# GpSimd's addition of two products in a state-space stage: the start condition without the wait for the values v

## The chip, the cores and the metric

The kernel runs on one core of one Trainium2 chip. The metric is the device time in microseconds, as the median of several executions. The engines are TensorE (PE in the profile, its weight loads PEld), VectorE (DVE), ScalarE (ACT), GpSimd (POOL) and SyncE (SP), which only issues DMAs here. Each engine works through its own instructions in order, and the engines wait for one another through semaphores.

## What is computed

The reference is a small transformer tower over 64 sequences of 128 tokens and 1024 channels. Its first part makes a state-space kernel for each of the 128 tokens and 64 channels of x, and that is all that the change touches:

```python
dt = jnp.exp(log_dt)
A = -jnp.exp(inv_A_real) + 1j * A_imag
dtA = A * dt[:, None]
Cc = Bc[None, :, :] * Cc
Cc = Cc * (jnp.exp(dtA) - 1.0) / A
V = jnp.exp(dtA[:, :, None] * ell)                  # ell = 0 .. 1023
K = 2.0 * jnp.einsum('chn,hnl->chl', Cc, V).real    # 64 x 128 x 1024
```

After it follow, for all 64 sequences, a layer norm, an attention with 32 heads, a second layer norm and a dense layer with low-rank experts, each with its residual.

## The kernel before

The program has three blocks with a barrier of all engines between them: `token_kernel` (the first stage, some 246 us), `prepare_weights` (to about 320 us) and `tower` (the rest, 64 pipelined turns).

`token_kernel` works through the 128 tokens in NCH = 16 chunks of CH = 8. The 1024 positions are cut into four parts of 256 (L1 = 4, L0 = 256). For chunk k, "z" are the coefficients (complex values of x times a table by token and part) and "v" are decaying sines and cosines over the 256 positions. TensorE multiplies z and v. Nearly all buffers have two halves, for even and odd chunks (r = ch % 2, nxt = 1 - r).

- VectorE, in `body(ch)`, in this order: a copy of the tables of chunk ch+1 (L405); the angles `u` of chunk ch+1 (L408), their whole turns `k` (L411), their fractions (L413); the two halves of `v` of chunk ch (L419, L420, which posts `s_v`); the products `z` and `z2` of chunk ch+1 out of `ct1` and `ct2` in PSUM (L428, L429, which posts `s_z12`); a maximum over a slice of the weights (L435). Ahead of L428 it waits until TensorE has finished with the same half of z (`s_kp`, the matmuls of chunk ch-1) and until GpSimd's addition of chunk ch-1 is done (`s_z`).
- GpSimd, in `body(ch)`: the addition `z = z + z2` of chunk ch over 2048 columns (L253, posts `s_z`), and then `swap(ch + 3)`, two products of 256 columns each which put a turned copy of x into `xs` (L240). `swap` waits for the DMA of x and for `s_ct`.
- TensorE: transposes of x and xs into ct1 and ct2 (`turn_c`, L463), for chunk ch+2; then 32 matmuls of chunk ch (L481), which wait for `s_z` and `s_v` of that chunk and for ScalarE to empty the four PSUM banks.
- ScalarE: the decay (L301) and the sine (L307) that v is made of, one chunk ahead, and eight copies per chunk from PSUM to `kout` (L292).
- SyncE: loads of x (L192) and of a part of the weights (L206), and the stores of `kout` (L213).

z of chunk k is thus made in `body(k-1)` and v of chunk k in `body(k)`. Between the two lie L435 and L405 to L413 for the next chunk.

Of the kernel before, what the change touches and what calls it, by code (L numbers as in the profile page):

```python
# [72 lines left out]
def token_kernel(nc, sem, x, log_dt, b_re_im, inv_a, a_imag, const, ident, w, tok_h):  # L73
# [3 lines left out]
    with ExitStack() as ctx:  # L77
# [68 lines left out]
        s_v = sem("v_ready")  # L146
# [10 lines left out]
        def chunks(eng, body):  # L157

            body(-1, 1)
            body(0, 0)  # L160
            body(1, 1)
            with eng.Fori(1, NCH // 2 - 2) as pair:
                body(pair * 2, 0)
                body(pair * 2 + 1, 1)
            for ch in range(NCH - 4, NCH):
                body(ch, ch % 2)

        def exists(ch):
            return not isinstance(ch, int) or 0 <= ch < NCH
# [61 lines left out]
        @block.gpsimd  # L231
        def _(pool):
            def swap(ch, r):

                pool.wait_ge(s_xin[r], (ch - r) * 16 + 32)
                if exists(ch - 2):

                    pool.wait_ge(s_ct, ch - 1)
                for a in range(2):
                    ins = nc.gpsimd.tensor_tensor(xs[:, r, :, :, a], xc[:, r, :, :, 1 - a],  # L240
                                                  const[:, C_ONE:C_ONE + 1].unsqueeze(1).to_broadcast([P, CH // 2, NS]), ALU.mult)
                ins.then_inc(s_swap, 1)

            def body(ch, r):
                if not exists(ch):
                    pool.wait_ge(s_tabin, 96)
                    swap(0, 0)
                    swap(1, 1)
                else:

                    pool.wait_ge(s_z12, ch + 1)
                    pool.wait_ge(s_v, ch + 1)
                    nc.gpsimd.tensor_tensor(z[:, r], z[:, r], z2[:, r], ALU.add).then_inc(s_z, 1)  # L253
                if exists(ch + 3):
                    swap(ch + 3, 1 - r)

            chunks(pool, body)

            pool.wait_ge(w["s_mx"], 1)
            nc.gpsimd.partition_all_reduce(w["mxa"][:, 0:1], w["mx"][:, 0:1], P,  # L260
                                           bass.bass_isa.ReduceOp.max).then_inc(w["s_all"], 1)
# [1368 lines left out]
```

## Time and profile before

| what | value |
|---|---|
| median of 3 executions | 3069.84 us (3069.07 to 3070.4) |
| the profiled execution | 3072.73 us |
| its span, first to last instruction | 3070.9 us |
| mean granted TensorE clock | 0.97 |
| busy share PE / DVE / ACT / POOL | 93% / 80% / 62% / 64% |
| first stage, until the next block's first instruction | 245.7 us |

The busy shares are averages over three blocks. The first stage is a twelfth of the span, and what bounds it has to be read from its own stretch. A timeline row gives the start, the duration, the engine, the line, the operation with its output and inputs, how many instructions were merged, and in brackets how long the engine had been idle before and who released it. Starts of neighbouring VectorE instructions lie up to 0.1 us closer than their durations say, as they overlap a little.

### The profile page before, as it was taken

What the parts mean: (1) busy time and instruction counts of PE and PEld (TensorE: products, weight loads), DVE (VectorE), ACT (ScalarE), POOL (GpSimd) and SP (SyncE); (2) the same over time, 40 slices, a digit from 0 to 9 for tenths busy, and PEclk for the clock granted to TensorE, in tenths of its full rate; (3) what the DMA queues carried; (4) which work ended last, traced back from release to release, by engine and by line L of the source; (5) the groups of instructions that cost most, each with busy time, mean ns of one, the idle gap of its engine ahead of it and who ended that gap; (6) DMA issues with size and microseconds to landing.
All of it is one profiled execution on the core that took longest, in us unless ns stands there. A gap on an engine that the chain in (4) does not pass through costs nothing.

```text
span 3070.9 us, 61939 instructions
## 1 busy us (share of the span) xinstructions
PE 2848.9 (93%) x16986; PEld 1413.5 (46%) x16986; DVE 2452.0 (80%) x8675; ACT 1899.1 (62%) x5933; POOL 1965.6 (64%) x1722
## 2 busy tenths in 40 slices
PE   4777579999999999999999999999999999999986
PEld 3655234444444444444444444444444444444432
DVE  7886468888888888888888888888888888888872
ACT  5774366566666666666666666666666666666651
POOL 2440167677766777777667776766677677677762
PEclk9887789999999999999999999999999999999988
DMA  6875276766676666666666666666666666666751
GB/s 182 205 195 131 55 138 148 140 148 145 147 148 149 148 145 146 146 145 146 151 148 144 147 145 149 145 151 144 146 145 148 148 143 151 146 149 143 144 119 52
DMA packets 1252624, 442.59 MB, mean 144 GB/s; under 512 B 1200049, under 2 KB 1208497, under 8 KB 1252417
## 3 DMA queue, kind: packets, MB, share of 16 engines
q1 hardware_dynamic: 1252416, 440.69, 65.2%
q14 instruction: 183, 1.49, 0.1%
q8 instruction: 25, 0.41, 0.1%
HBM read 88.22 MB, written 67.11 MB: 51 GB/s over the span
## 4 chain that ended last, share of the span: by engine, by line
PE 29%; DVE 21%; issue 16%; POOL 13%; ACT 8%; DMA 2%; DVEq 1%; ACTq 0%; POOLq 0%; SPq 0%
PE bank_b L1446 14%; PE bank_a L1446 11%; DVE heads L1267 6%; ACT probs L1088 6%; DVE probs L1213 6%; POOL p_hl L1013 4%; POOL probs L1009 4%; POOL rope_a L1019 2%; DVE share L1222 2%; POOL xy_hl L1028 2%; PE score L1417 1%; DVE r L1295 1%; DVE r L1302 1%; DVE zs L1375 1%; PE pv L1435 1%
## 5 line engine op out<-in xcount | busy, mean ns | idle before, releaser
L1088 ACT ACTIVATE probs<-probs,negmax 128x128 f32<-128x128 f32 x2048 | 789.7, 387 | 265.7 <-DVE negmax L1213 265.7
L1013 POOL TENSOR_TENSOR p_hl<-probs,p_hl 128x512 f16<-128x512 f32 x512 | 615.2, 1202 | 346.9 <-ACT p_hl L1097 344.8
L1009 POOL TENSOR_TENSOR probs<-probs,rsum 128x512 f32<-128x512 f32 x512 | 556.7, 1087 | 219.0 <-DVE rsum L1224 217.8
L1446 PE MATMUL bank_a<-qkv_hi,xt 128*128 128x512 f16 x2048 | 656.4, 382 | 28.9 <-DMA xt<-xy_hl 28.9
L1446 PE MATMUL bank_b<-b_hi,yt 128*128 128x512 f16 x2048 | 644.5, 381 | 0.0
L1213 DVE CUSTOM_DVE_ANT_0 probs<-score,table,scal 128x128 f32<-128x128 f32 x2048 | 596.2, 347 | 49.3 <-issue 48.6
L1097 ACT ACTIVATE p_hl<-probs 128x512 f16<-128x512 f32 x512 | 319.9, 625 | 427.0 <-POOL probs L1009 419.3
L1267 DVE TENSOR_TENSOR heads<-rope_a,heads 128x512 f16<-128x512 f32 x320 | 397.7, 1258 | 36.4 <-ACT heads L1118 36.4
L1446 PE MATMUL bank_a<-qkv_lo,xt 128*128 128x512 f16 x1024 | 391.2, 382 | 0.0
L1446 PE MATMUL bank_b<-b_lo,yt 128*128 128x512 f16 x1024 | 390.8, 382 | 0.0
L1446 PE MATMUL bank_b<-o_hi,at_lo 128*128 128x512 f16 x1024 | 388.9, 380 | 0.0
L1446 PE MATMUL bank_b<-o_hi,at_hi 128*128 128x512 f16 x1024 | 388.7, 380 | 0.0
L1446 PE MATMUL bank_b<-o_lo,at_hi 128*128 128x512 f16 x1024 | 388.7, 380 | 0.0
L1088 ACT ACTIVATION_READ_ACCUMULATOR probs<-probs,negmax 128x1 f32 x2048 | 382.9, 187 | 0.0
L1118 ACT ACTIVATE heads<-rope_a 128x512 f16<-128x512 f32 x320 | 192.7, 621 | 246.8 <-POOL rope_a L1019 241.7
L1446 PEld LDWEIGHTS bank_a<-qkv_hi,xt 128*128 128x128 f16 x2048 | 201.5, 98 | 272.2 <-issue 33.4
L1446 PE MATMUL bank_c<-qkv_hi,xt 128*128 128x512 f16 x1024 | 325.9, 380 | 0.0
L1446 PEld LDWEIGHTS bank_b<-b_hi,yt 128*128 128x128 f16 x2048 | 201.2, 98 | 223.0 <-issue 6.0
L1028 POOL TENSOR_TENSOR xy_hl<-xyn,xy_hl 128x1024 f16<-128x1024 f32 x128 | 272.9, 2132 | 30.7 <-ACT xyn L1130 25.8
L1222 DVE TENSOR_TENSOR share<-sums,small 128x4 f32<-128x4 f32 x512 | 197.6, 386 | 67.6 <-ACT probs L1088 67.6
L1019 POOL TENSOR_TENSOR rope_a<-rope_a,rope_b 128x512 f32<-128x512 f32 (+1 forms) x192 | 208.8, 1088 | 37.3 <-DVE rope_b L1250 34.7
L1417 PE MATMUL score<-kstack,stack 128*128 128x128 f16 x2048 | 198.6, 220 | 24.7 <-DVE negmax L1213 17.9
(201 smaller groups left out, 4458.6 us busy)
## 6 DMA issues: line engine op xcount, KB each, us to landing
tok_h<-kout SPq DMA_DIRECT2D x64, 512.0 KB, 5.5
hin<-tok_h SPq DMA_DIRECT2D x64, 512.0 KB, 3.3
r<-tok_h SPq DMA_DIRECT2D x64, 512.0 KB, 3.6
out_dram<-r SPq DMA_DIRECT2D x64, 512.0 KB, 2.9
probs_t<-p_hl SPq DMA_TRANSPOSE x512, 2.8
xc<-in_x_dram SPq DMA_DIRECT2D x32, 128.0 KB, 4.2
raw_a<-in_L_attn_wq_dram SPq DMA_DIRECT2D x1, 4096.0 KB, 13.8
raw_b<-in_L_attn_wo_dram SPq DMA_DIRECT2D x32, 128.0 KB, 3.7
```

The lines of the kernel that those rows point to most:

```text
L1009: TT(x, x, rsum[:, u % 4].unsqueeze(2).to_broadcast([P, GR, T]), ALU.mult).then_inc(s_norm, 1)
L1013: TT(p_hl[:, u % 2, 1], probs[:, u % 4], p_hl[:, u % 2, 0], ALU.subtract).then_inc(s_plo, 1)
L1019: TT(rope_a[:, 0:hs], rope_a[:, 0:hs], rope_b[:, 0:hs], ALU.add).then_inc(s_rope2, 1)
L1028: TT(xy_hl[:, 1], xyn[:, :], xy_hl[:, 0], ALU.subtract).then_inc(done, 1)
L1088: ins = A(probs[:, u % 4, g], probs[:, u % 4, g], ACT.Exp, bias=negmax[:, u % 4, g:g + 1], scale=-1.0, accum_out=sums[:, u % 4, g:g + 1])
L1097: A(p_hl[:, u % 2, 0], probs[:, u % 4], ACT.Copy).then_inc(s_phi, 1)
L1118: A(dst, src, ACT.Copy).then_inc(s_hhi, 1)
L1213: ins = V.tensor_tensor_reduce(probs[:, u % 4, g], score[u % 2][:, g], mask, col(U_SC), 3e38, ALU.add, ALU.min, negmax[:, u % 4, g:g + 1])
L1222: TT(share[:, u % 4], sums[:, u % 4], small[:, :], ALU.mult).then_inc(s_share, 1)
L1267: TT(dst, full_.unsqueeze(2).to_broadcast([P, 8, 2, HD]), hi, ALU.subtract).then_inc(s_hlo, 1)
L1417: ins = MM(score[u % 2][:, g], stack[:, h // 8, h % 8], kstack[:, par, u], start=True, stop=True)
L1446: ins = MM(bank, x(c), w[:, c, cols], start=(c == 0 and i == 0), stop=(c == KC - 1 and i == 2))
```

## The change

GpSimd's addition of a chunk no longer waits for VectorE's values v of that chunk. It begins when both products are there. TensorE still waits for `s_z` and for `s_v` ahead of its matmuls, so the values v are still complete when they are read.

```diff
                 else:
 
                     pool.wait_ge(s_z12, ch + 1)
-                    pool.wait_ge(s_v, ch + 1)
                     nc.gpsimd.tensor_tensor(z[:, r], z[:, r], z2[:, r], ALU.add).then_inc(s_z, 1)
                 if exists(ch + 3):
                     swap(ch + 3, 1 - r)
```

## Rows read from the trace of the kernel before

**Rows 1.** The head of the profile page: the span.
```profile
span 3070.9 us, 61939 instructions
```
**Rows 2.** Waits, 28 to 246 us: total us, times, longest.
```profile
POOL z L253 <- DVE v L420: 110.0, 16, 10.3
PE kps L481 <- POOL z L253: 48.7, 15, 8.4
...
POOL xs L240 <- DMA xc<-in_x_dram: 23.5, 1, 23.5
...
DVE z L428 <- PE kps L481: 21.0, 7, 3.8
```
**Rows 3.** Timeline of VectorE, one chunk after another: start, us.
```profile
131.23 2.29 DVE L428 TENSOR_TENSOR z<-ct,tabc 128x2048 f32<-128x2048 f32 x1 [2.49 <-PE kps L481]
...
136.73 1.23 DVE L408 TENSOR_TENSOR u<-const,tabc 128x1024 f32<-128x1024 f32 x1
...
141.06 1.28 DVE L420 SCALAR_TENSOR_TENSOR v<-u,const,v 128x1024 f32<-128x1024 f32 x1
142.25 2.28 DVE L428 TENSOR_TENSOR z<-ct,tabc 128x2048 f32<-128x2048 f32 x1
144.45 2.28 DVE L429 TENSOR_TENSOR z<-ct,tabc 128x2048 f32<-128x2048 f32 x1
146.65 0.94 DVE L435 TENSOR_REDUCE part_max<-raw_a  x1
147.51 0.19 DVE L405 COPY tabc<-tab 128x80 f32 x1
147.73 1.52 DVE L408 TENSOR_TENSOR u<-const,tabc 128x1024 f32<-128x1024 f32 x1
```
**Rows 4.** Timeline of GpSimd over the same stretch.
```profile
142.48 4.51 POOL L253 TENSOR_TENSOR z<-z 128x2048 f32<-128x2048 f32 x1 [7.92 <-DVE v L420]
146.95 1.22 POOL L240 TENSOR_TENSOR xs<-xc,const 128x256 f32<-128x256 f32 x2
```
**Rows 5.** TensorE: timeline, one line's durations (min/median/max ns), a group (busy, mean ns).
```profile
147.12 10.10 PE L481 MATMUL kps<-v,z 128*128 128x256 f32 x32 [4.61 <-POOL z L253]
...
L481 PE MATMUL kps<-v,z x512: 379/379/796, 46.4 to 241.3; 128*128 128x256 f32 x171
...
L463 PE MATMUL ct<-const,xc 128*128 128x128 f32 x64 | 17.2, 301 | 5.8 <-DVE z L429 4.4 <-ACT tab L282 1.4
```
**Rows 6.** Tower: VectorE and GpSimd side by side, and durations of two lines (min/median/max).
```profile
1500.33 2.36 POOL L1057 TENSOR_TENSOR r<-r,bias 128x1024 f32<-128x1024 f32 x1
1501.06 2.19 DVE L1267 TENSOR_TENSOR heads<-rope_a,heads 128x512 f16<-128x512 f32 x1
1502.74 1.52 POOL L1013 TENSOR_TENSOR p_hl<-probs,p_hl 128x512 f16<-128x512 f32 x1
...
L1375 DVE TENSOR_TENSOR zs<-za,zs x64: 224/1143/1155, 474.0 to 3062.1; 128x64 f16<-128x64 f32 x64
...
L1013 POOL TENSOR_TENSOR p_hl<-probs,p_hl x512: 1145/1157/1638, 382.5 to 3007.1; 128x512 f16<-128x512 f32 x171
```
**Rows 7.** Timeline of VectorE at the first two chunks.
```profile
31.48 2.28 DVE L428 TENSOR_TENSOR z<-ct,tabc 128x2048 f32<-128x2048 f32 x1
...
36.11 1.23 DVE L408 TENSOR_TENSOR u<-const,tabc 128x1024 f32<-128x1024 f32 x1
...
41.63 2.28 DVE L428 TENSOR_TENSOR z<-ct,tabc 128x2048 f32<-128x2048 f32 x1
```
**Rows 8.** Timeline at the last two chunks: VectorE, ScalarE, TensorE.
```profile
219.44 2.28 DVE L428 TENSOR_TENSOR z<-ct,tabc 128x2048 f32<-128x2048 f32 x1
...
221.63 3.30 ACT L301 ACTIVATE v<-const,tabc 128x256 f32<-128x256 f32 x8
...
224.23 12.56 PE L481 MATMUL kps<-v,z 128*128 128x256 f32 x48 [5.41 <-POOL z L253]
```
**Rows 9.** Stretch 122 to 147 us: length, busy (x) by engine, granted clock, DMA.
```profile
122.00:147.00 25.00, 18.04 (x80) 14.96 (x80) 22.31 (x19) 20.14 (x38) 11.47 (x8) 0.92 0.84 211
```

## The prediction

> **What bounds the kernel now.** I read the views in this order. The page gives the span [rows 1]; the changed line belongs to the first stage only, so everything after it can at most be shifted as a whole by the barrier. Then the waits of that stage [rows 2]: GpSimd waits 110.0 us for v ahead of its 16 additions, TensorE 48.7 us for those additions, and VectorE 21.0 us in 7 places for TensorE's matmuls. Then the timeline of one pair of chunks [rows 3, 4, 5]. The reader should see the ring there. v of a chunk ends at 142.34 (141.06 + 1.28). The addition starts 0.14 us later and takes 4.51. TensorE starts at 147.12, takes 10.10 to 157.22, and only then may VectorE write that half of z again. In every second chunk this ring ends last, and VectorE idles for it. In the others VectorE is the limit: its cycle without idle time is 142.25 - 131.23 = 11.02 us [rows 3]. The stage from the first L428 to the last, 31.48 to 219.44 [rows 7, 8], is 187.96 us: 10.15 for the first cycle, and 14 cycles that hold 14 x 11.02 = 154.3, the 21.0 idle and some 2 us that come below. So VectorE is nearly the bound already; 21 us is all there is to win on it.
>
> **What the change moves.** It removes 16 waits and adds no instruction. The addition of chunk k starts right after L429 of chunk k and no longer after L420 of chunk k. L428's start to L429's end is 144.45 + 2.28 - 142.25 = 4.48 us [rows 3]; with the 0.14 us of the present release the addition would run from 4.62 to 9.13 us of VectorE's cycle. Now it runs beside L428 and L429, which read one operand from PSUM, and these take 2.28 us beside the addition as the one at 131.23 (2.29) does without it [rows 3, 4]. After the change it runs beside L435 (0.94), L405 (0.19) and L408 to L420.
>
> **What that costs VectorE.** L408, L413, L419 and L420 read two operands in SBUF. What happens to such an instruction beside GpSimd is in the tower [rows 6]. L1267 starts at 1501.06 and takes 2.19 us, until 1503.25, 0.56 us after GpSimd's L1057 has ended at 1502.69: it was held for the rest of that instruction. L1013, queued right behind, takes 1.52 us there and 1.157 us as a median, so it was held in turn while L1267 ran. L1375 takes 0.224 us at best and 1.143 as a median, close to one whole L1013. In the first stage itself L408 takes 1.23 us alone and 1.52 beside L240 [rows 3, 4], ending 149.25 - 148.17 = 1.08 us after it. So the row says: one waits for the other's end, and they take turns.
>
> The Trainium skill says the same in SBUF — State Buffer, Who interferes with whom: a VectorE instruction with two SBUF inputs and a GpSimd instruction that reads SBUF exclude each other for a whole instruction. The L408 rows agree. The page also counts copies among what can be held, and holding L405 would add its 0.19 us in each cycle; the row at 147.51 took 0.19 beside L240 [rows 3, 4], so this trace gives no such hold.
>
> **The sum per cycle.** L408 is due at 5.48 (147.73 - 142.25) and would end at 6.71 unheld. Held until the addition ends at 9.13 it ends at 10.21. That is 3.50 us per cycle. The 0.94 us of L435 are hidden under the addition, one operand only, and the rest of the cycle is shifted. VectorE's cycle becomes 14.52 us, times 14 is 203.3 us. In the first cycle there is no L435: the addition would start at 31.48 + 4.48 + 0.14 = 36.10, the moment at which L408 starts (36.11) [rows 7]. Whoever is first, 4.51 us of addition come between VectorE's instructions, about 4.4 after overlap: 10.15 + 4.4 = 14.55.
>
> **L240 behind it.** The two instructions of `swap` now follow the addition while VectorE is held or in L408 to L420, and turns are taken. The unknown is what they cost per cycle: 0.29 at least (1.52 - 1.23, [rows 3]), and their whole 1.22 at most [rows 4]. I take 0.9, two turns of 0.6 less the 0.15 us by which a held L408 runs shorter than its 1.23, since the tower's rows show full turns. There are 12 such cycles: 10.8 us (3.5 to 14.6). `swap` waits for no DMA but once at the start [rows 2]; with longer cycles the loads of x have more time.
>
> **Who takes over.** TensorE: a chunk's matmuls can start as soon as v ends, with the addition long done. They and the transposes take at most 10.1 + 17.2/16 = 11.2 us [rows 5], against 14.5 or more. So VectorE's 21.0 us of idle time for TensorE [rows 2] vanish in either case; that is the gain, and it is in the sum, since the old 187.96 holds them. ScalarE is busy 20.1 of 25 us for two chunks [rows 9], 10.1 each, and covered too. Cover would go if TensorE were at its lower clock for good: 0.92 is granted now [rows 9], and 7.4 us of matmuls at full clock would be 15, beside 2 of transposes: 17 against 15.4.
>
> **The tail.** For chunk 14 TensorE starts with v instead of at 224.23, up to 4.8 us earlier relative to 219.44; ScalarE's decay until 224.93 [rows 8] and the stores stay in the way of the last copies, and v of chunk 15 is held by the last addition. I take 3.5 us of gain, between 0 and 4.8.
>
> **Total.** 14.55 + 203.3 + 10.8 = 228.7 against 187.96: +40.7, less 3.5: +37.2 us. The profiled execution would go from 3072.73 to about 3110; the median is 2.9 us below that one, so 3069.84 + 37.2 = 3107.0. Bounds: 14.55 + 203.3 + 3.5 - 187.96 - 4.8 = +28.6; 14.55 + 203.3 + 14.6 - 187.96 + 0.19 x 14 = +47.2. That is 3098 to 3117.
>
> **The rivals.**
> 1. Faster: the addition is hidden. It would need VectorE to be held for less than it now idles. The point is (21.0 + 3.5)/14 = 1.75 us per cycle. With no hold, z0 to z15 would be 10.15 + 14 x 11.2 (TensorE's 11.2 is then the limit) = 167, so -21, less 3.5 of tail: 3045. For it: 110 us of waiting fall away, and VectorE and GpSimd run side by side undisturbed with L428. Against it: all that the addition then meets reads two SBUF operands, and [rows 6] show a full hold for just that kind. 8%.
> 2. No change: a hold of about 1.75 us per cycle, for instance if VectorE had a turn inside the addition. No row shows a turn inside an instruction. 3%, 3064 to 3076.
> 3. It doesn't do what it says: `swap` of the chunk before, ahead of the addition in GpSimd's queue, waits for x and so the addition starts late. It waits once now [rows 2]. The addition would then meet only part of L408 to L420 and the loss would be smaller: half of it is 3088. 3%.
> 4. Slower than forecast: TensorE falls to the lower clock in its longer gaps (the maximum of 796 ns against 379 [rows 5] shows that level here) and takes 17 us per chunk, 1.6 more than VectorE's 15.4: 14 x 1.6 = +22, so 3129. The granted 0.92 speaks against a lasting fall. 4%.
>
> **How the numbers follow.** The hold forecast has 82%, rivals as above, to 100%. A measurement can tell about 0.2%, 6 us, from no change. Faster 0.08, same 0.03, slower 0.89. The forecast's own bounds are 3098 to 3117; I widen to 3094 and 3121 for the tail, the clock's phase in the next block and part of rival 4. That leaves rivals 1, 2, 3 and most of 4 out, under 2 in 10.
>
> **What would show it.** In the profile after: the additions released by L429 (z12) and 0.14 us after it; L408 (the first of them after an addition) near 4.7 us and no longer 1.23; starts of L428 14.5 to 15.7 us apart, all alike; VectorE's idle time for TensorE gone; TensorE released by L420; one of L411 or L413 lengthened by 0.5 where L240 takes its turn; the stage ending near 283 us and not 245.7, and the rest as before. It is wrong if L408 stays at 1.23 us (rival 1), if additions wait for anything but z12 (rival 3), or if L428 still waits for TensorE (rival 4).

## The result and the profile after

The kernel with the change takes 3107.0 us as the median of 4 executions (3105.87 to 3108.47), the kernel before, run beside it, 3070.12 us (3069.07 to 3070.42). The ratio is 1.012, with a 95% interval of 1.0104 to 1.0136: slower by 36.9 us. The profiled execution took 3105.87 us, its span is 3104.0 us against 3070.9 [rows 1].

Below the removed line all line numbers are one less than before, from L404 on in VectorE's part (L404 is the old L405, L427 and L428 are the old L428 and L429). L240 is unchanged. Each of the experiments below has line numbers of its own, as its edit adds lines; the text says which instruction is meant.

First the timeline of VectorE in the kernel after, for one chunk of the steady part, to be held against [rows 3]:

```profile
137.87 2.28 DVE L427 TENSOR_TENSOR z<-ct,tabc 128x2048 f32<-128x2048 f32 x1
140.07 2.28 DVE L428 TENSOR_TENSOR z<-ct,tabc 128x2048 f32<-128x2048 f32 x1
142.27 0.94 DVE L434 TENSOR_REDUCE part_max<-raw_a  x1
143.13 3.88 DVE L404 COPY tabc<-tab 128x80 f32 x1
147.05 1.56 DVE L407 TENSOR_TENSOR u<-const,tabc 128x1024 f32<-128x1024 f32 x1
148.65 0.98 DVE L410 TENSOR_SCALAR k<-u,const 128x1024 int32<-128x1024 f32 x1
149.67 1.22 DVE L412 TENSOR_TENSOR u<-u,k 128x1024 f32<-128x1024 f32 x1
150.81 1.22 DVE L418 TENSOR_TENSOR v<-v,u 128x1024 f32<-128x1024 f32 x1
151.94 1.28 DVE L419 SCALAR_TENSOR_TENSOR v<-u,const,v 128x1024 f32<-128x1024 f32 x1
153.14 2.28 DVE L427 TENSOR_TENSOR z<-ct,tabc 128x2048 f32<-128x2048 f32 x1
```

and GpSimd over the same stretch, against [rows 4]:

```profile
142.43 4.53 POOL L252 TENSOR_TENSOR z<-z 128x2048 f32<-128x2048 f32 x1 [8.62 <-DVE z L428]
146.92 2.17 POOL L240 TENSOR_TENSOR xs<-xc,const 128x256 f32<-128x256 f32 x2
```

The addition starts 0.08 us after L428's end (142.35) and is as long as ever. The copy of the tables, a matter of 0.19 us, takes 3.88: it ends at 147.01, 0.05 us after the addition. Then L407 (the first product of the angles) and L410 (the whole turns) take 0.33 and 0.23 us more than their 1.23 and 0.75 alone, beside the two instructions of L240, which take 2.17 us together and not 1.22. Only L434, with one operand, ran beside the addition as if nothing were there. The cycle is 153.14 - 137.87 = 15.27 us, against 11.02 before without idle time.

The waits of the stage, 28 to 283 us of the kernel after, against [rows 2] (total us, times, longest):

```profile
POOL z L252 <- DVE z L428: 132.9, 16, 10.2
PE kps L480 <- DVE v L419: 62.9, 12, 8.6
```

VectorE's wait for TensorE is gone from the list, where 21.0 us stood before; TensorE waits for v and no longer for the addition. The ring through TensorE was cut as it should be. What was cut was paid for on VectorE about three times over: some 63 us of standing (3.68 us in each of 14 cycles, 0.59 more in 12 of them, 4.82 in the first), against 21.0 us of waiting for TensorE and some 2 us of turns with L240 that the kernel before had.

The bill, from the two profiled executions: first L428/L427 to the last, 187.96 us before and 258.99 - 31.10 = 227.89 after, +39.9. From there to the next block's first instruction 245.72 - 219.44 = 26.3 before and 281.63 - 258.99 = 22.6 after, -3.6. And the first L427 starts 0.4 us earlier in the kernel after (31.10 against 31.48). That makes the first stage 35.9 us longer. The last two blocks, in windows that start where each kernel's next block does:

Kernel before (length, busy (x) by engine, granted clock, DMA):

```profile
245.70:457.70 212.00, 139.36 (x709) 83.12 (x710) 130.46 (x384) 104.02 (x261) 63.15 (x64) 0.76 0.46 100
457.70:3070.90 2613.20, 2556.03 (x15628) 1203.53 (x15626) 2128.14 (x8093) 1627.32 (x5371) 1810.83 (x1606) 0.99 0.66 143
```

Kernel after:

```profile
281.60:490.80 209.20, 135.65 (x685) 79.63 (x686) 128.12 (x372) 102.55 (x255) 61.53 (x63) 0.77 0.44 100
490.80:3104.00 2613.20, 2558.25 (x15653) 1204.59 (x15651) 2129.66 (x8105) 1628.65 (x5376) 1811.74 (x1608) 0.99 0.66 143
```

I cut the windows 2613.20 us from the end; what is left of the blocks after the first stage is 212.0 and 209.2 us. So the two spans differ by 33.1 us, 35.9 in the first stage and -2.8 behind it, in a stretch where the granted clock moves (0.76 and 0.77). Of this pair of executions, the one before was 2.6 us above its median and the one after 1.1 us below, and that is the 3.7 us or so between 33.1 and the 36.9 of the medians. No run shows the cause of the 2.8 us.

### The profile page after: what moved, and what is told of

Read it like the earlier page. It is cut to its first block, busy times and chain, and to the rows that moved or that the text cites. A ratio compares the mean times of both kernels' runs of the same rounds, so it can differ in the third digit from the quotient of the medians.

```text
span 3104.0 us, 61923 instructions
## 1 busy us (share of the span) xinstructions
PE 2860.9 (92%) x16986; PEld 1421.0 (46%) x16986; DVE 2515.3 (81%) x8675; ACT 1897.6 (61%) x5933; POOL 1978.8 (64%) x1722
## 4 chain that ended last, share of the span: by engine, by line
PE 30%; DVE 20%; issue 15%; POOL 12%; ACT 8%; DMA 1%; DVEq 0%; ACTq 0%; POOLq 0%; SPq 0%
PE bank_b L1445 14%; PE bank_a L1445 11%; DVE heads L1266 6%; ACT probs L1087 6%; DVE probs L1212 5%; POOL p_hl L1012 4%; POOL probs L1008 4%; POOL rope_a L1018 2%; DVE share L1221 2%; POOL xy_hl L1027 2%; PE score L1416 1%; PE bank_c L1445 1%; DVE r L1301 1%; DVE r L1294 1%; PE pv L1434 1%
## 5 line engine op out<-in xcount | busy, mean ns | idle before, releaser
L480 PE MATMUL kps<-v,z 128*128 128x256 f32 x512 | 147.6, 457 | 81.0 <-DVE v L419 62.9
```

The source lines that it names most:

```text
L480: ins = nc.tensor.matmul(kps[h % 4][:, q], z[:, r, h, 2 * q:2 * q + 2].rearrange("p a b -> p (a b)"), v[:, r, h], start=True, stop=True)
```

## The experiments

The theory: while GpSimd's addition reads its two operands from SBUF, some of VectorE's instructions stand until it has ended, namely the copy and the products with both operands in SBUF. Its products with one operand in PSUM don't (2.28 us with and without the addition), nor does the maximum (0.94). The change moved the addition from beside those products out of PSUM to beside the copy and the angles. The rivals are named with each experiment.

**Half an addition in the changed kernel.** If the length of the addition is what VectorE stands for, half of it must give half back.

```diff
-                    nc.gpsimd.tensor_tensor(z[:, r], z[:, r], z2[:, r], ALU.add).then_inc(s_z, 1)
+                    nc.gpsimd.tensor_tensor(z[:, r, 0:4], z[:, r, 0:4], z2[:, r, 0:4], ALU.add).then_inc(s_z, 1)
```

> The changed kernel with GpSimd's addition cut to heads 0 to 3 of a chunk, 1024 columns and not 2048 (the sum for heads 4 to 7 is left out). Theory of the hold (VectorE stands until the addition has ended): the addition ends 2.25 us earlier in each of 16 cycles, so VectorE's cycle falls from 15.27 to 13.0 us and the stage by 14 x 2.25 + 2.25 + 2.2 = 36 us: 3071 us. The copy of the tables takes 1.6 us and not 3.88. Rival (the loss comes from the order in which the engines are released, not from the length of the addition): 3100 us or more.

Measured: 3074.6 us, 1.0012 of the kernel before (1.0003 to 1.0022); from 3107.0 that is 32.4 us back. The cycle is 13.1 us (14 cycles from 44.25 to 227.48). VectorE and GpSimd in this run:

```profile
141.81 1.71 DVE L404 COPY tabc<-tab 128x80 f32 x1
```

```profile
141.11 2.35 POOL L252 TENSOR_TENSOR z<-z 128x1024 f32<-128x1024 f32 x1 [5.56 <-DVE z L428]
```

The copy ends at 143.52, 0.06 us after the shorter addition (143.46). The rival, that the order of release costs the time, would have left the loss where it was. It falls, though by 3.6 us less than I expected: the cycle came nearly as forecast (13.1 for 13.0), but the stretch from the last L427 to the next block is 22.6 us in both kernels (250.07 - 227.48 here), and not 2.2 us shorter.

**Half an addition in the kernel before.** The same edit on the other side measures what the ring was worth, which is what the change was after.

> The kernel before with the same half addition (the sum for heads 4 to 7 is left out). Theory: the addition lies in the ring v, addition, matmuls, next products, which ends last in 7 pairs of chunks; 2.25 us less in each takes 15.7 of VectorE's 21.0 us of idle time, with some 2 us at the end of the stage: 3052 us. No instruction of VectorE becomes shorter. Rival (VectorE's own work is the bound and its idle time costs nothing): 3068 us.

Measured: 3053.95 us, 0.9945 (0.9929 to 0.9962): 17 us less. VectorE's idle time for TensorE falls from 21.0 to 10.4 us in 7 places, less than the 15.7 that I expected. Another 2 us are turns with L240 that are gone: `swap` now ends before the copy, and L408 takes 1.23 us in every chunk, where 7 chunks had 1.52. Of the rest, the stretch from the last L428 to the next block gives 3.9 us (229.30 - 206.91 = 22.4 against 26.3). A shorter way from v to the matmuls is worth having where it holds nobody.

**The addition behind the copy.** In the changed kernel a second wait, on the copy of the next tables, lets the copy pass first. It asks whether the copy alone is a special case.

```diff
                     pool.wait_ge(s_z12, ch + 1)
+                    pool.wait_ge(s_tabc, ch + 2 if exists(ch + 1) else NCH)
```

> The changed kernel with a second wait ahead of the addition, on the copy of the next chunk's tables, so that the copy is over before the addition begins. Theory of the hold (any VectorE instruction with two operands in SBUF, or at its double rate, is held): the copy takes 0.19 us again, VectorE's first product of the angles runs first, the addition waits for it and then holds the next one, the whole turns, by 4.5 us. The 0.94 us under the maximum are lost as cover: 0.8 us more per cycle, 3118 us. Rival (the copy alone is held, the products run beside the addition): the hold is gone, 3050 to 3060 us.

Measured: 3114.06 us, 1.0142 (1.0125 to 1.0158), so 7 us above the changed kernel where I expected 11. VectorE and GpSimd of this run:

```profile
146.83 0.18 DVE L405 COPY tabc<-tab 128x80 f32 x1
147.05 1.23 DVE L408 TENSOR_TENSOR u<-const,tabc 128x1024 f32<-128x1024 f32 x1
148.31 4.90 DVE L411 TENSOR_SCALAR k<-u,const 128x1024 int32<-128x1024 f32 x1
```

```profile
147.10 5.57 POOL L253 TENSOR_TENSOR z<-z 128x2048 f32<-128x2048 f32 x1 [7.72 <-DVE tabc L405]
```

The copy is short again. L408, the first product of the angles, was first, and now the addition stands: 5.57 us for 4.52. L411 then stands until 148.31 + 4.90 = 153.21, as long as the addition ran (152.67) and its own work after it. So whichever comes first keeps the other out, and it isn't the copy alone. L411, the whole turns, has one operand in SBUF and a constant: one operand does not keep an instruction out of this. The cycle is 15.86 us, 0.57 more than in the changed kernel. In the two cycles without `swap` it is (267.04 - 236.75)/2 = 15.15 us against 14.70, so the cover under the maximum was worth 0.45 and not 0.8; the other 0.12 are longer turns with L240.

**`swap` beside the products.** In the changed kernel a wait for v ahead of `swap` takes L240 away from the angles.

```diff
                 if exists(ch + 3):
+                    pool.wait_ge(s_v, ch + 1)
                     swap(ch + 3, 1 - r)
```

> The changed kernel with a wait for v of the same chunk ahead of the two products of swap, so that they run beside VectorE's products out of PSUM. Theory: the turns that they took from the angles (1.56 for 1.23 us, 0.98 for 0.75) go back, 0.57 us in each of 12 cycles, 7 us: 3100 us, and the cycle is 14.7 us. Rival (the later x transposes hold up TensorE and through it VectorE, or the turns cost nothing): 3107 us or more.

Measured: 3098.55 us, 1.0091 (1.0074 to 1.0108), 8.5 us less than the changed kernel. The cycle is 14.70 us in all 14 places behind the first, which is 14.44. VectorE:

```profile
139.64 3.89 DVE L405 COPY tabc<-tab 128x80 f32 x1
143.57 1.23 DVE L408 TENSOR_TENSOR u<-const,tabc 128x1024 f32<-128x1024 f32 x1
144.83 0.75 DVE L411 TENSOR_SCALAR k<-u,const 128x1024 int32<-128x1024 f32 x1
```

and GpSimd:

```profile
149.43 1.18 POOL L240 TENSOR_TENSOR xs<-xc,const 128x256 f32<-128x256 f32 x2 [5.95 <-DVE v L420]
```

The copy still stands for the addition, but the turns behind it are gone, on both engines: L240 is back at 1.18 us. This settles the second term of the sum.

**Only writes on GpSimd.** In the changed kernel the addition became an addition of 8 columns and two fills with a constant (the sum itself is left out), to see which access is the one that matters.

```diff
-                    nc.gpsimd.tensor_tensor(z[:, r], z[:, r], z2[:, r], ALU.add).then_inc(s_z, 1)
+                    nc.gpsimd.tensor_tensor(z2[:, r, 7, 3, 56:64], z2[:, r, 7, 3, 56:64], z2[:, r, 7, 3, 56:64], ALU.add)
+                    nc.gpsimd.memset(z2[:, r, 0:7], 0.5)
+                    nc.gpsimd.memset(z[:, r], 0.5).then_inc(s_z, 1)
```

> The changed kernel in which the addition is replaced by an addition of 8 columns and two fills with a constant, of 1792 and 2048 columns, which read nothing from SBUF; the real sum is left out. Two accounts of the hold: if GpSimd's reading is what excludes VectorE's second operand, the products with two operands in SBUF keep their 1.23 us beside the fills, and only an instruction at the double rate, with two writes at a time (the copy, the whole turns), is held; if any activity of GpSimd excludes them, the first product after the copy is held as well where a fill is still running. Time: between 3045 and 3090 us, as the fills may be shorter than 4.5 us.

Measured: one execution of 3094.28 us, above the 3045 to 3090 that I gave; I read its trace and not its time. In the steady part the copy (L406 here) takes 2.82 us and ends with the second fill, so the fills, too, hold it for their whole length, and the turns of L240 come on top as before. The case that tells the accounts apart best is the last chunk, where v comes right after the maximum, with no copy between. VectorE, and then GpSimd:

```profile
246.93 0.94 DVE L436 TENSOR_REDUCE part_max<-raw_a 128x1 f32<-128x768 f32 x1
248.07 1.23 DVE L420 TENSOR_TENSOR v<-v,u 128x1024 f32<-128x1024 f32 x1 [0.20 <-ACT v L302]
249.22 1.28 DVE L421 SCALAR_TENSOR_TENSOR v<-u,const,v 128x1024 f32<-128x1024 f32 x1
```

```profile
247.24 1.59 POOL L253 MEMSET z<- 128x1792 f32 x1
248.76 1.81 POOL L254 MEMSET z<- 128x2048 f32 x1
```

The same place of the changed kernel, VectorE and then GpSimd, with the real addition:

```profile
264.52 4.65 DVE L418 TENSOR_TENSOR v<-v,u 128x1024 f32<-128x1024 f32 x1 [0.19 <-ACT v L300]
```

```profile
263.55 4.53 POOL L252 TENSOR_TENSOR z<-z 128x2048 f32<-128x2048 f32 x1 [10.18 <-DVE z L428]
```

A product with two operands in SBUF runs at its own 1.23 us beside a fill and takes 4.65 beside an addition. The copy stands in both cases. The first chunk of the run with fills shows the other half again, with no copy involved:

```profile
36.40 1.23 DVE L409 TENSOR_TENSOR u<-const,tabc 128x1024 f32<-128x1024 f32 x1
37.66 2.70 DVE L412 TENSOR_SCALAR k<-u,const 128x1024 int32<-128x1024 f32 x1
```

```profile
36.47 1.59 POOL L253 MEMSET z<- 128x1792 f32 x1
38.00 1.81 POOL L254 MEMSET z<- 128x2048 f32 x1
```

The product (L409) takes its own 1.23 us, and the whole turns behind it (L412) 2.70 for 0.75, past the end of the second fill at 39.81. So a product with two operands stands only while GpSimd reads; the copy and the whole turns stand also while it only writes.

The Trainium skill has this rule, in SBUF — State Buffer, Who interferes with whom: an instruction of VectorE with two SBUF inputs contends with one of GpSimd that reads SBUF, not with one that only writes it, while copies at the double rate contend with either. This pair of stretches agrees: 1.23 us beside the fill, 4.65 beside the addition, 2.82 for the copy beside the fills.

**The addition in two pieces, behind v.** If the way from v to the matmuls is worth some 20 us and an early addition can't be had for nothing, the addition can stay beside the products and TensorE can start on the first heads when their part is done. The kernel before with:

```diff
-                    nc.gpsimd.tensor_tensor(z[:, r], z[:, r], z2[:, r], ALU.add).then_inc(s_z, 1)
+                    nc.gpsimd.tensor_tensor(z[:, r, 0:4], z[:, r, 0:4], z2[:, r, 0:4], ALU.add).then_inc(s_z, 1)
+                    nc.gpsimd.tensor_tensor(z[:, r, 4:8], z[:, r, 4:8], z2[:, r, 4:8], ALU.add).then_inc(s_z, 1)
...
-                        dve.wait_ge(s_z, ch)
+                        dve.wait_ge(s_z, ch * 2)
...
-                pe.wait_ge(s_z, ch + 1)
                 pe.wait_ge(s_v, ch + 1)
                 for h in range(CH):
+                    if h in (0, 4):
+                        pe.wait_ge(s_z, ch * 2 + (0, 4).index(h) + 1)
```

> The kernel before, with its wait for v, and the addition cut into two instructions of 1024 columns; TensorE starts on heads 0 to 3 after the first. Nothing is left out. Theory: the full addition lies beside the products out of PSUM, where nothing is held, and the ring through TensorE is 2.2 us shorter, as in the run with half an addition: 3054 us, VectorE's idle time falls from 21.0 to some 6 us, and no instruction of VectorE is longer than before. Rival (what counted with half an addition was GpSimd's or the ports' free time, not TensorE's earlier start): 3068 us or more.

Measured: 3053.67 us, 0.9943 (0.9929 to 0.9957): 17 us less, as with half an addition, and nothing is left out. VectorE's idle time for TensorE is 3.0 us in 5 places, where I expected some 6. That no instruction of VectorE would be longer missed: in places `swap`, pushed back by the second piece, now meets the copy.

```profile
151.36 0.59 DVE L406 COPY tabc<-tab 128x80 f32 x1
```

**Four pieces**, of 1, 2, 2 and 3 heads, all behind v, with the counts of the semaphore to match:

> As the run with two pieces, cut into four, of 1, 2, 2 and 3 heads, all behind v. Theory: TensorE starts 0.7 us after v and not 4.6; the ring is 3.9 us shorter, VectorE's idle time is gone and its own 11.1 us per cycle are the bound: 3047 us. Rival (ScalarE's copies or the later pieces hold TensorE all the same): no better than two pieces, 3054 us.

Measured: 3051.61 us, 0.993 (0.9916 to 0.9943). I expected 3047. The idle time is gone, but the cycle is 11.71 us, 0.7 more than the 11.02 that VectorE needs alone. VectorE's and GpSimd's rows say why (L408 is the copy in this kernel, L411 the first product of the angles):

```profile
151.75 0.57 DVE L408 COPY tabc<-tab 128x80 f32 x1
152.35 1.56 DVE L411 TENSOR_TENSOR u<-const,tabc 128x1024 f32<-128x1024 f32 x1
```

```profile
149.86 1.82 POOL L256 TENSOR_TENSOR z<-z 128x768 f32<-128x768 f32 x1
151.64 1.18 POOL L240 TENSOR_TENSOR xs<-xc,const 128x256 f32<-128x256 f32 x2
```

Four instructions end later than one (146.71 to 151.68, 4.97 us for 4.52), and `swap` behind them reaches into the copy and L411: 0.38 and 0.33 us per cycle.

**The first piece early.** Four pieces, of which the first no longer waits for v: the change under study for one eighth of the addition.

> As the run with four pieces, but the first piece (256 columns, some 0.6 us) starts when both products are there, which is the change under study for one eighth of the addition; the others wait for v. Theory of the hold: this piece runs from 4.62 to 5.2 us of VectorE's cycle, under the 0.94 us of the maximum, which isn't held, and ends before the copy of the tables at 5.27, so it costs nothing and TensorE starts at v: 3047 us, up to 0.6 us per cycle less than four pieces where TensorE still binds. Rival (any early start of GpSimd costs VectorE its whole length or more): 14 x 0.6, 8 us above the run with four pieces.

Measured: 3052.49 us, 0.9939 (0.9925 to 0.9952), level with four pieces. The expectation had the piece under the maximum, and that missed. GpSimd:

```profile
151.15 1.19 POOL L240 TENSOR_TENSOR xs<-xc,const 128x256 f32<-128x256 f32 x2
152.30 0.74 POOL L252 TENSOR_TENSOR z<-z 128x256 f32<-128x256 f32 x1
```

The piece stands in its queue behind `swap`, which stands behind the late pieces of the chunk before, and so it runs 1 us later than its semaphore allows and takes its turns with the angles. The cycle is 11.64 us against 11.71, so an early start of one eighth neither won nor cost anything that can be told.

**Two uneven pieces**, of 2 and 6 heads, behind v:

> The kernel before with the addition in two instructions of 512 and 1536 columns, both behind v; TensorE starts on heads 0 and 1 after the first. Nothing is left out. The run with four pieces is bound by VectorE at 11.71 us per cycle, because its pieces take 4.97 us in all and push the two products of swap against the copy (0.56 for 0.19 us) and the first product of the angles (1.56 for 1.23); the run with two even pieces has a shorter sum (4.70) but still 0.2 to 0.7 us of idle time in places. Theory: TensorE starts 1.3 us after v, early enough, the pieces take 4.75 us in all, and the cycle is 11.4 to 11.5 us: 14 x 0.25 = 3.5 us less than four pieces, 3048 us. Rival (the number of pieces makes no difference once TensorE starts early): 3051 to 3054 us.

Measured: 3049.22 us, 0.9929 (0.9915 to 0.9943), with a cycle of 11.42 us in 13 of 15 places. That is the fastest median of the study, 22 us under the kernel before. Its interval overlaps those of the other kernels in pieces, so an order among them isn't shown; that all of them beat both kernels is.

## Why the prediction was right, and where a step of it was not

The prediction gave 3107.0 us within 3094 to 3121, with 89% for slower. The measured median is 3107.0. The agreement to the digit is luck: terms of the sum missed in opposite directions. The hold came out 0.18 x 14 = 2.5 us dearer and the first cycle 0.4, L240 3.7 us cheaper. The first stage grew by 35.9 us and not by 37.2.

- *What bounds the kernel now*: right. VectorE's 21.0 us of idle time went, and half an addition in the kernel before got 17 us, 10.6 of them from that idle time.
- *The start of the addition*: right. It was forecast 4.62 us into the cycle and stands at 142.43 - 137.87 = 4.56.
- *That the products out of PSUM are not held*: right, but the row that it was read from doesn't show it. The L428 at 131.23 was taken for one without the addition; the addition of the chunk before ran beside it until 133.41:

```profile
128.89 4.52 POOL L253 TENSOR_TENSOR z<-z 128x2048 f32<-128x2048 f32 x1 [5.61 <-DVE v L420]
```

  The kernel after has the comparison: L427 at 137.87 takes 2.28 us with GpSimd idle from 133.82 to 142.43.
- *The hold per cycle*: 3.50 us forecast. In the cycles without `swap` the cycle is (258.99 - 229.60)/2 = 14.70 us, 3.68 above 11.02. The missing 0.18 us are the step "this trace gives no such hold" for the copy, which failed. The prediction set aside what the Trainium skill says of copies (SBUF — State Buffer, Who interferes with whom) for one row, the copy at 147.51 beside L240, and the copy proved to be the very instruction that stands, in 14 of 16 chunks. L240 there are two instructions of some 0.6 us, of which the first ends at 147.56 and the second starts at 147.52: the copy fell where one gave way to the other, so that row was no evidence. In the run with two pieces the copy starts at 151.36, 0.08 us behind the second of the two (151.28 to 151.88), and takes 0.59 us, to 151.95. The price, 0.19 x 14, stood in the upper bound.
- *L240 behind it*: 0.9 us forecast within 0.29 and 1.22, from full turns in the tower. Measured 15.29 - 14.70 = 0.59 (183.53 us for the 12 cycles from 46.07 to 229.60), on L407 and L410 together; the run with the late `swap` gave it back. Mis-sized by 0.3 x 12 = 3.7 us. The turns were there, but held instructions add only 0.33 and 0.23; no run shows why so little.
- *The first cycle*: 14.55 forecast, 46.07 - 31.10 = 14.97 measured. L240's turns fell in here as well, and the sum had no term for that.
- *Who takes over*: right. Neither TensorE nor ScalarE holds VectorE in the changed kernel, but for 0.2 us at the last chunk, as before.
- *The tail*: -3.5 forecast, -3.6 measured.
- *The sum*: z0 to z15 228.7 forecast, 227.89 measured. The stage was to end near 283 us and ends at 281.6.
- *What would show it*: L408 "near 4.7 us" was wrong; it is the copy that is long, 3.88 us, and L407 took 5.52 us only in the first cycle, which has no maximum to let GpSimd in first. The whole turns (L411 before, L410 now) lengthened by 0.23 and not 0.5.
- *The rivals*: against the faster one stood that all the addition meets reads two operands in SBUF. That is not so: the copy and the whole turns read one, and both are held all the same (the copy for 3.88 us here, the whole turns for 4.90 in the run with the addition behind the copy). The faster one needed a hold under 1.75 us per cycle; it is 3.7, and half an addition, which brings it to 1.5 us, and 2.1 with the turns, lands at 3074.6, near that point. GpSimd's additions waited for z12 in all 16 places, so the change does what it says. TensorE's granted clock was 0.86 over the stage, 0.91 before, and VectorE never waited for its matmuls, so the fourth rival had no part either.

## What to carry to other kernels

A wait that looks superfluous may keep two engines apart: before it goes, list what the released instruction will then run beside, operand by operand. Here an addition of GpSimd that reads SBUF cost nothing beside VectorE's products with an operand in PSUM or beside its maximum. Beside the copy, the whole turns or a product with two operands in SBUF VectorE stood for what was left of it, some 3.7 us. One input only is no safe sign. When the consumer is what waits, cut the producer in two and let the consumer start on the first part: that won 17 to 22 us here, where starting the producer early cost 37.

## What the runs showed of the hardware

- A copy of 80 columns can stand as long as any: 0.19 us of work took 3.88 beside an addition and 2.82 beside fills with a constant. A fill, which reads nothing, holds a copy and leaves a two-operand product alone (1.23 us).
- One operand in SBUF does not save an instruction from this: the whole turns, 0.75 us alone, took 4.90 beside the addition and 2.70 beside the fills. The maximum over 768 columns, with one operand too, took 0.94 beside either.
- Being held works both ways and by whole instructions: the addition itself took 5.57 us for 4.52 when VectorE's product was first.
- GpSimd's additions in these runs took, for 256, 512, 768, 1024, 1536 and 2048 columns, 0.72, 1.27, 1.82, 2.35, 3.44 and 4.52 us, with neighbours overlapping by some 0.04. The two even pieces take 4.68 us in all (146.06 to 150.74 in the run with two pieces), so a cut costs some 0.16 us of GpSimd's time.
